# A two-layer attention and feed-forward kernel: weight transform moved into a routed stage, input and output in four parts, feed-forward loops written out

## The chip, the cores and the metric

The kernel runs on one core of a Trainium2 chip. The time is the device time of one execution in microseconds (us), the median of several runs. Engines: PE (TensorE, matrix products; PEld is its weight load), DVE (VectorE), ACT (ScalarE), POOL (GpSimd), SP (SyncE, which here only issues DMAs). Every engine runs its own list of instructions in order; semaphores tie the lists together.

## The reference

The input has 2 x 1024 tokens of 256 channels, all float32. Five stages that matter here follow each other, each adding to the residual `X`:

- layer 0: attention with 16 heads (input normed twice), a feed-forward with 8 routed experts of which each token takes 2, and a shared one; then a wide attention with one head, and the same routed feed-forward again;
- layer 1: causal attention with 16 heads, then a dense feed-forward; causal attention with 32 query and 8 key heads, then the same dense feed-forward again.

The dense feed-forward of layer 1 is, cut to its core:

```
h = silu(xn @ W1.T) * (xn @ W3.T)        # 1024 hidden channels
y = fwht(h) @ W2.T                       # fwht: normalized Walsh-Hadamard transform of length 1024
X = X + y
```

As the transform is linear and symmetric, the kernel applies it once to the 1024 x 256 matrix `W2.T` instead of to `h`, and keeps the result in DRAM as `down`.

## The kernel before, in words

`build` (L2334) keeps the whole residual `X` in SBUF (128 partitions x 16 tiles x 256 channels). Work is cut into phases (class `Phase`, L40). At a phase's end its semaphores are cleared and all engines meet in a barrier (L64), so nothing of one phase overlaps the next. In order:

1. `setup` (L225): POOL makes an identity matrix and two masks.
2. `hadamard_down` (L2005), named `had`: SP loads the 1 MB of down weights and, behind them, all 2 MB of `X` (L2020, L2021). DVE builds a 128 x 128 Hadamard matrix in 7 levels of an add and a subtract (L2038, L2039), then does 3 levels over the eight 128-row blocks of the weights (L2048, L2049; 128 x 1024 elements each). PE multiplies the two in plain float32 (4 matmuls, L2057), ACT scales (L2064), SP stores 1 MB to `down` (L2023) and waits for that store and for `X`.
3. Layer 0: `normed` `a0_n` (L243), the projections `a0_p`, attention `a0_at`, out projection, then `routed_ffn` `m0` (L1511), wide attention `b0`, `routed_ffn` `m1`.
4. Layer 1: `a1`, `gated_ffn` `f0` (L1260), `b1`, `gated_ffn` `f1`.
5. `store` (L2324): one DMA of 2 MB from `X` to the output, and a wait for it.

Names in the profile have their digits left out (`a_n_xt` is `a0_n_xt` or `a1_n_xt`).

`normed` takes 16 tiles in two groups: tiles 0 to 3, then 4 to 15. For each group DVE does `bn_stats` (L314), small steps with two square roots on ACT, and then the even tiles' scaling (L336), while ACT scales the odd ones (L371). PE turns the tiles in four chunks (L351), ACT rounds (L389), DVE takes the rest (`lows`, L308), after all of its scaling. Beside it SP loads the projection weights and POOL multiplies in the gains and cuts them in two parts (L116, L120, L122).

`routed_ffn` runs one list of STEPS = 73 software-pipelined steps, the same on PE, ACT and DVE. Steps 0 to 23 start the 16 token tiles of the shared expert and the gate; POOL scatters tokens by expert (indirect DMAs, L1653); from step FIRST = 24 on each step starts one of 46 blocks of 128 gathered rows. In a block step DVE does `low` (L1868), `product` (L1878), `hidden_low` (L1886), and from step ADD_AT = 56 on also one `add` (L1960) of a row gathered back by POOL (L1666). SP first queues 18 loads of cut weights (L1615), later the block loads and stores. The phase ends with the remaining adds. PE's buffers `xT` and `hp` are two of its four PSUM tiles.

`gated_ffn` does 4 chunks of 512 tokens x 8 experts (128 hidden channels each) = 32 steps n, written as a hardware loop of two trips with 16 steps each (`Fori(0, NCH // 2)`, L1365, L1380, L1467), with register-based waits. In step n PE does `hidden(n)` (12 matmuls of 512 columns) and `down(n - 2)` (12 of 256 columns, `f_py`); ACT does silu (L1386) and rounds (L1393); DVE multiplies (L1471), adds `py` to `X` (L1458) and takes the rest (L1480). At each trip's end the last two `down` and `add` are done in a drain. `py` is one buffer, so `down(n)` waits for `add(n - 1)` (L1353). DVE gives starting credits by `sem_inc` (L1400), which PE's first `hidden` waits for. SP loads experts 3 to 7 within the phase, 0 to 2 within the norm ahead; POOL cuts them.

Of the kernel before, what the change touches and what calls it, by code (L numbers as in the profile page):

```python
# [23 lines left out]
P = 128  # L24
# [170 lines left out]
def nth(n):  # L195

    return n + 1
# [45 lines left out]
def normed(nc, name, X, ident, xn, second_eps=None, gain=None, shift=None, weights=(), experts=None):  # L243
# [9 lines left out]
    with Phase(nc, name) as ph:  # L253
# [16 lines left out]
        preparation = Preparation(ph, weights)  # L270
        if experts is not None:
            experts.semaphores(ph)
        with nc.Block() as block:
            @block.sync
            def _(sp):
                if affine:
# [15 lines left out]
            def _(dve):  # L292
# [967 lines left out]
def gated_ffn(nc, name, X, xn, ident, experts, rest):  # L1260
# [6 lines left out]
    E, W1, ahead = experts.w1.shape[0], experts.w1.shape[2], experts.ahead  # L1267
    w1hi, w1lo, w2hi, w2lo = experts.w1hi, experts.w1lo, experts.w2hi, experts.w2lo
    gate_w, ghi, glo = experts.gate, None, None
    if gate_w is not None:  # L1270
        ghi, glo = experts.ghi, experts.glo
    K2 = 2 if rest else 1
    tiles = 3 if rest else 2
    UO = 64
    EX = E - 1


    RH = 3 if 2 * E % 3 == 0 else 4
    with Phase(nc, name) as ph:
        experts.semaphores(ph)  # L1280
        sg = ph.sb("sg", [P, 2, 2, CH])
        hf = ph.sb("hf", [P, 2, K2, CH])
        hhi, hlo = ph.sb("hhi", [P, RH, K2, CH], F32R), ph.sb("hlo", [P, RH, K2, CH], F32R)
        pg = [ph.psum(f"pg{u}", [P, 3, CH]) for u in range(2)]
        py = ph.psum("py", [P, TPC, D])
        zeroed = ph.sem("zeroed")
        zeros = 3 if gate_w is not None else 2
        g_full, sg_ok, h_ok, hi_ok, lo_ok, y_full, y_out = (
            ph.sem(n) for n in ("g_full", "sg_ok", "h_ok", "hi_ok", "lo_ok", "y_full", "y_out"))
        if gate_w is not None:  # L1290
            lt = ph.sb("lt", [EX, NCH, CH])
            lg = ph.sb("lg", [P, NT, EX])
            small = ph.sb("small", [P, 2, NT])
            top = ph.sb("top", [P, NT, 8])
            topi = ph.sb("topi", [P, NT, 8], mybir.dt.uint32)
            topf = ph.sb("topf", [P, NT, 2])
            number = ph.sb("number", [P, NT, EX])
            chosen = ph.sb("chosen", [P, 2, NT, EX])
            cw = ph.sb("cw", [P, NT, E])
            gcut, gmul, glt, gturn, gs, gexp = (  # L1300
                ph.sem(n) for n in ("gcut", "gmul", "glt", "gturn", "gs", "gexp"))
        with nc.Block() as block:
            @block.sync
            def _(sp):
                experts.load(sp, ahead, E)

            @block.gpsimd
            def _(pool):
                if gate_w is not None:
                    pool.memset(cw[:, :, :], 1.0).then_inc(zeroed, 1)  # L1310
                if rest:

                    pool.memset(hhi[:, :, 1, :].bitcast(F32), 0.0).then_inc(zeroed, 1)
                    pool.memset(hlo[:, :, 1, :].bitcast(F32), 0.0).then_inc(zeroed, 1)

# [3 lines left out]
            def _(pe):  # L1319
                if gate_w is not None:  # L1320

                    for c in range(NCH):
                        at = slice(c * CH, (c + 1) * CH)
                        three_terms(pe, pg[c % 2][:, c // 2, :],
                                    [((ghi[:, k, :], glo[:, k, :]), (xhi[:, k, at], xlo[:, k, at]))
                                     for k in range(KT)]).then_inc(gmul, 1)
                    pe.wait_ge(glt, NCH)
                    for t in range(NT):
                        ins = pe.transpose(pg[0][:, 2, t * EX:(t + 1) * EX], lt[:, t // TPC, (t % TPC) * P:(t % TPC + 1) * P],
                                           ident[0:EX, 0:EX])  # L1330
                    ins.then_inc(gturn, 1)

                    pe.wait_ge(gs, 1)

                def hidden(j, k):
                    n, e = 2 * E * j + k, k % E
                    at = bass.ds(2 * CH * j + CH * (k // E), CH)
                    if ahead <= k < E:
                        pe.wait_ge(experts.lo_cut, k - ahead + 1)

                    pe.wait_ge(h_ok, two_back(n))
                    for m in range(tiles):
                        cs = slice(m * P, (m + 1) * P) if m < 2 else slice(2 * P, W1)
                        ins = three_terms(pe, pg[k % 2][0:cs.stop - cs.start, m, :],
# [4 lines left out]
                def down(j, k):  # L1349
                    n, e = 2 * E * j + k, k % E  # L1350
                    pe.wait_ge(lo_ok, nth(n))

                    pe.wait_ge(y_out, nth(n))  # L1353
# [1139 lines left out]
```

## Time and profile before

| | us |
|---|---|
| median of 3 runs | 2524.82 (2523.38 to 2525.8) |
| the profiled execution | 2521.32 |
| its span, first to last instruction or DMA | 2519.6 |
| PE busy | 2163.4 (86%) |
| DVE busy | 1684.8 (67%) |
| ACT busy | 1329.8 (53%) |
| POOL busy | 371.4 (15%) |

The span is one execution; the runs' median is 3.5 us above the profiled execution's own time. Busy shares are means over phases that differ much: since a barrier stands between phases, what bounds the time is read phase by phase.

### The profile page before, as it was taken

What the parts mean: (1) busy time and instruction counts of PE and PEld (TensorE: products, weight loads), DVE (VectorE), ACT (ScalarE), POOL (GpSimd) and SP (SyncE); (2) the same over time, 40 slices, a digit from 0 to 9 for tenths busy, and PEclk for the clock granted to TensorE, in tenths of its full rate; (3) what the DMA queues carried; (4) which work ended last, traced back from release to release, by engine and by line L of the source; (5) the groups of instructions that cost most, each with busy time, mean ns of one, the idle gap of its engine ahead of it and who ended that gap; (6) DMA issues with size and microseconds to landing.
All of it is one profiled execution on the core that took longest, in us unless ns stands there. A gap on an engine that the chain in (4) does not pass through costs nothing. (4 is left out here: it accounts for less than half of the span.)

```text
span 2519.6 us, 40505 instructions
## 1 busy us (share of the span) xinstructions
PE 2163.4 (86%) x13236; PEld 1255.7 (50%) x13236; DVE 1684.8 (67%) x4564; ACT 1329.8 (53%) x2768; POOL 371.4 (15%) x416
## 2 busy tenths in 40 slices
PE   3779999988983897993789997997899999999797
PEld 2422333327882776892533334786433333333686
DVE  4489999927555544655588874556788888883655
ACT  2626777775552333562536675334276676676332
POOL 2340101003323100423120003201100000000400
PEclk7758999998995998996879998998699999999899
DMA  2255534215441002552544420101211000000100
GB/s 86 67 104 157 78 56 96 48 71 202 144 138 49 1 0 103 192 152 79 128 52 53 53 28 22 32 0 33 66 19 18 17 18 17 18 15 1 51 1 33
DMA packets 114583, 157.36 MB, mean 62 GB/s; under 512 B 25672, under 2 KB 87624, under 8 KB 113000
## 3 DMA queue, kind: packets, MB, share of 16 engines
q1 hardware_dynamic: 108248, 138.18, 22.6%
q0 software_dynamic: 6144, 16.79, 2.1%
q8 instruction: 102, 1.67, 0.3%
q14 instruction: 89, 0.73, 0.1%
HBM read 101.86 MB, written 57.49 MB: 63 GB/s over the span
## 5 line engine op out<-in xcount | busy, mean ns | idle before, releaser
L1092 ACT ACTIVATE a_at_PR<-a_at_s 128x512 f32<-128x512 f32 (+3 forms) x896 | 439.0, 555 | 209.7 <-PE a_at_s L1004 159.1
L1117 DVE TENSOR_REDUCE a_at_mxp<-a_at_s 128x1 f32<-128x512 f32 x640 | 405.0, 683 | 42.5 <-PE a_at_s L989 40.9
L1092 ACT ACTIVATE b_at_PR<-b_at_s 128x512 f32<-128x512 f32 (+3 forms) x768 | 342.9, 490 | 145.1 <-PE b_at_s L1008 99.6
L1114 DVE CUSTOM_DVE_ANT_0 b_at_junk<-b_at_s,b_at_mask 128x128 bf16<-128x128 f32 (+3 forms) x512 | 237.9, 486 | 51.8 <-PE b_at_s L989 36.0
L1023 PE MATMUL a_at_o<-a_at_PR,a_at_VS 128*32 128x512 f32 (+3 forms) x1792 | 218.2, 559 | 0.1
L989 PE MATMUL a_at_s<-a_at_K,a_at_Q 99*128 99x512 bf16 (+1 forms) x560 | 203.8, 374 | 6.2 <-DVE a_at_mxp L1114 3.5
L1117 DVE TENSOR_REDUCE b_at_mxp<-b_at_s 128x1 f32<-128x512 f32 x256 | 175.8, 687 | 29.1 <-PE b_at_s L989 28.0
L1004 PE MATMUL a_at_s<-a_at_Q,a_at_K 99*128 99x512 bf16 (+3 forms) x560 | 189.0, 357 | 5.3 <-ACT a_at_PR L1092 5.1
L1023 PE MATMUL b_at_o<-b_at_PR,b_at_VS 128*32 128x512 f32 (+3 forms) x1536 | 163.6, 498 | 0.1
L989 PE MATMUL b_at_s<-b_at_K,b_at_Q 99*128 99x512 bf16 (+1 forms) x480 | 153.1, 339 | 9.8 <-DVE b_at_mxp L1114 6.2
L989 PE MATMUL a_at_s<-a_K,a_Q 99*128 99x512 bf16 (+1 forms) x336 | 137.1, 427 | 17.2 <-PEq L64 11.3
L1004 PE MATMUL b_at_s<-b_at_Q,b_at_K 99*128 99x512 bf16 (+1 forms) x480 | 147.2, 326 | 0.3 <-ACT b_at_PR L1092 0.3
L989 PEld LDWEIGHTS a_at_s<-a_at_K,a_at_Q 99*128 99x128 bf16 x560 | 54.8, 98 | 165.6 <-DVE a_at_mxp L1117 89.7
L1114 DVE CUSTOM_DVE_ANT_0 a_at_junk<-a_at_s,a_at_mask 128x128 bf16<-128x128 f32 (+3 forms) x256 | 118.7, 485 | 23.6 <-PE a_at_s L989 17.2
L1004 PE MATMUL a_at_s<-a_Q,a_K 99*128 99x512 bf16 (+2 forms) x336 | 118.5, 365 | 0.7 <-ACT a_at_PR L1092 0.5
L1386 ACT ACTIVATE f_sg<-f_pg 128x512 f32<-128x512 f32 x64 | 38.3, 599 | 141.3 <-PE f_pg L220 141.3
L1471 DVE TENSOR_TENSOR f_hf<-f_sg,f_pg 128x512 f32<-128x512 f32 x64 | 44.0, 688 | 99.2 <-ACT f_sg L1386 99.2
L989 PEld LDWEIGHTS b_at_s<-b_at_K,b_at_Q 99*128 99x128 bf16 x480 | 46.5, 98 | 124.3 <-DVE b_at_mxp L1114 64.3
L220 PE MATMUL f_pg<-f_xhi,f_e_w1hi 128*128 x256 | 101.8, 398 | 7.3 <-DVEq L1400 7.3
L1008 PE MATMUL b_at_s<-b_at_mask_kq,b_at_ident_bf 128*128 128x128 bf16 x512 | 106.6, 221 | 0.0
L220 PE MATMUL m_hp<-m_whi,m_xhi 128*128 (+1 forms) x248 | 94.0, 379 | 13.1 <-DVE m_xlo L1868 9.3
L989 PE MATMUL b_at_s<-b_K,b_Q 99*128 99x512 bf16 (+3 forms) x288 | 95.1, 358 | 9.8 <-DVE b_at_mxp L1114 5.8
(355 smaller groups left out, 4982.9 us busy)
## 6 DMA issues: line engine op xcount, KB each, us to landing
m_xb<-xs SPq DMA_DIRECT2D x92, 128.0 KB
ys<-m_ysb SPq DMA_DIRECT2D x92, 128.0 KB, 1.7
cuts<-a_at_w_cut SPq DMA_DIRECT2D x9, 1232.0 KB, 5.4
m_whi<-cuts SPq DMA_DIRECT2D x18, 616.0 KB, 14.5
m_wlo<-cuts SPq DMA_DIRECT2D x18, 616.0 KB, 15.5
a_at_Q<-q SPq DMA_DIRECT2D x60, 128.0 KB
a_at_K<-k SPq DMA_DIRECT2D x60, 128.0 KB
q<-a_p_q SPq DMA_DIRECT2D x48, 128.0 KB, 1.8
```

What stands on the lines that cost most here:

```text
L220: last = pe.matmul(out, a, b, start=start and n == 0 and m == 0, stop=stop and n == len(pairs) - 1 and m == 2)
L989: pe.matmul(s1[:, bank1(q, n), 0:cols], Q[u][0:ROWS, h, qt * P:(qt + 1) * P], K[u][0:ROWS, h % kh, kc * CH:kc * CH + cols], start=True, st ...
L1004: ins = pe.matmul(s2[:, bank, q0:CH], K[u][0:ROWS, h % kh, kt * P:(kt + 1) * P], Q[u][0:ROWS, h, c * CH + q0:(c + 1) * CH], start=True, st ...
L1008: ins = pe.matmul(s2[:, bank, q0:q0 + P], ident_bf[:, :], mask_kq[:, :], start=False, stop=True)
L1023: ins = pe.matmul(o[32 * h:32 * h + 32, c, q0:CH], VS[u][:, kt, h % kh, :], PR[:, n % 4, h, q0:CH], start=kt == 0, stop=n in ends)
L1092: act.activation(PR[:, n % 4, h, q0:CH], s2[:, bank2(q, n, h), q0:CH], ACT.Exp, scale=scale).then_inc(p_ready, 1)
L1114: dve.tensor_tensor_reduce(junk[:, bank, 0:cols], s1[:, bank, 0:cols], mask[:, CH - cols:CH], 1.0, NEG, ALU.add, ALU.max, to).then_inc(s1_ ...
L1117: dve.tensor_reduce(to, s1[:, bank, 0:cols], AX.X, ALU.max).then_inc(s1_free, 1)
L1386: ins = act.activation(sg[:, h, 0, :], pg[h][:, 0, :], ACT.Silu)
L1471: ins = dve.tensor_tensor(hf[:, h, 0, :], sg[:, h, 0, :], pg[h][:, 1, :], ALU.mult)
```

## The change

- `hadamard_down` and `store` are gone as phases.
- `normed` takes `source`: for `a0_n` SP first issues four loads of 512 KB of `X` (tiles 0 to 3, 4 to 7, ...), then the weights' loads. DVE waits for each part ahead of its first `bn_stats`.
- `routed_ffn` takes `transform`, for `m0` alone. SP queues the load of the raw down weights behind the 18 cut-weight loads. DVE does the 21 instructions of the transform (a copy, 14 on the 128 x 128 matrix, 6 on 128 x 1024), one in each of the steps 28 to 48, after `hidden_low` and ahead of `add`. After its last step PE does the 4 float32 matmuls into `xT` and `hp`, ACT scales each of the 4 results, and SP, after its last block store, stores `down` and waits for it. Five semaphores are added.
- `gated_ffn` is written out: 32 steps in a row with constant waits, no trips, no credits, `py` in two buffers (`down(n)` waits for `add(n - 2)`), each `add` waits for the one before. For `f1` SP stores each of the four chunks of `X` (512 KB) as soon as its last `add` is done, and waits for all four.
- Code for a gate in `gated_ffn` that neither call used is removed.

The diff, cut to what runs:

```diff
 def normed(...):
+                if source is not None:
+                    rows = source.rearrange("b (n p) d -> p (b n) d", p=P)
+                    for c in range(NCH):
+                        at = slice(c * TPC, (c + 1) * TPC)
+                        sp.dma_start(X[:, at, :], rows[:, at, :]).then_inc(x_in[c], 16)
...
                     for t in range(a, b):
+                        if source is not None and t % TPC == 0:
+                            dve.wait_ge(x_in[t // TPC], 16)
                         ins = dve.bn_stats(stats[:, t, :], X[:, t, :])
...
 def gated_ffn(...):
-        py = ph.psum("py", [P, TPC, D])
+        py = [ph.psum(f"py{u}", [P, TPC, D]) for u in range(2)]
...
                 experts.load(sp, ahead, E)
+                if out is not None:
+                    rows = out.rearrange("b (n p) d -> p (b n) d", p=P)
+                    for c in range(NCH):
+                        sp.wait_ge(y_out, (c + 1) * E)
+                        ts = slice(c * TPC, (c + 1) * TPC)
+                        sp.dma_start(rows[:, ts, :], X[:, ts, :]).then_inc(stored, 16)
+                    sp.wait_ge(stored, 16 * NCH)
...
-                pe.sem_inc(y_full, RH)
-                with pe.Fori(0, NCH // 2) as j:
-                    for k in range(2 * E):
-                        hidden(j, k)
-                        if k >= 2:
-                            down(j, k - 2)
-                    down(j, 2 * E - 2)
-                    down(j, 2 * E - 1)
+                def down(n):
+                    e = n % E
+                    pe.wait_ge(lo_ok, n + 1)
+                    if n >= 2:
+                        pe.wait_ge(y_out, n - 1)
+                    for t in range(TPC):
+                        ts = slice(t * P, (t + 1) * P)
+                        ins = three_terms(pe, py[n % 2][:, t, :],
+                                          [((hhi[:, n % RH, ts], hlo[:, n % RH, ts]), (w2hi[:, e, 0, :], w2lo[:, e, 0, :]))])
+                    ins.then_inc(y_full, 1)
+                for n in range(N):
+                    hidden(n)
+                    if n >= 2:
+                        down(n - 2)
+                down(N - 2)
+                down(N - 1)
...
 def routed_ffn(...):
+            tw = [ph.sb(f"tw{u}", [P, NB, D]) for u in range(2)]
+            th = [ph.sb(f"th{u}", [P, P]) for u in range(2)]
+            BUTTERFLIES_AT = FIRST + 4
...
+                if transform is not None:
+                    sp.dma_start(tw[0][:, :, :], raw.rearrange("(k p) n -> p k n", p=P)).then_inc(t_loaded, 16)
...
+                if transform is not None:
+                    sp.wait_ge(t_scaled, 4)
+                    sp.dma_start(out.rearrange("k o p n -> p (k o) n"), tw[0][:, :, :]).then_inc(t_stored, 16)
+                    sp.wait_ge(t_stored, 16)
...
+                if transform is not None:
+                    pe.wait_ge(t_step, 1 + 2 * 7 + 2 * 3)
+                    pe.wait_ge(mul_ok, NT + DYN)
+                    for q in range(NB // 2):
+                        pe.matmul((xT, hp)[q // 2][:, q % 2, :], th[1][:, :], tw[1][:, 2 * q:2 * q + 2, :],
+                                  start=True, stop=True).then_inc(t_mul, 1)
...
+                def butterfly(n):
+                    if n:
+                        dve.wait_ge(t_step, 1 + 2 * ((n - 1) // 2))
+                    if n == 0:
+                        dve.tensor_copy(th[0][:, :], ident[:, :]).then_inc(t_step, 1)
+                        return
+                    level, low = divmod(n - 1, 2)
+                    if n == 15:
+                        dve.wait_ge(t_loaded, 16)
...
+                    dve.tensor_tensor(c[:, :, low, :], a[:, :, 0, :], a[:, :, 1, :],
+                                      (ALU.add, ALU.subtract)[low]).then_inc(t_step, 1)
...
+                    if transform is not None and BUTTERFLIES_AT <= i < BUTTERFLIES_AT + 21:
+                        butterfly(i - BUTTERFLIES_AT)
...
-        hadamard_down(nc, "had", ident, i["ffn_w2"], down, i["L0_attn_a_x"], X)
         for phase in [*layer0(), *layer1()]:
             phase()
-        store(nc, X, out)
```

## Rows read from the trace of the kernel before

**Rows 1.** The page, part 1: busy time, share, instructions.

```profile
PE 2163.4 (86%) x13236; PEld 1255.7 (50%) x13236; DVE 1684.8 (67%) x4564; ACT 1329.8 (53%) x2768; POOL 371.4 (15%) x416
```

**Rows 2.** Timeline, transform phase: start, duration, engine, line, instruction, idle before.

```profile
3.34 0.23 DVE L2038 TENSOR_TENSOR had_h<-had_h 128x64 f32<-128x64 f32 x1
...
8.84 1.23 DVE L2048 TENSOR_TENSOR had_w<-had_w 128x1024 f32<-128x1024 f32 x1 [2.77 <-DMA had_w<-in_ffn_w]
...
16.05 6.73 PE L2057 MATMUL had_acc<-had_w,had_h 128*128 128x512 f32 x8 [16.05 <-DVE had_w L2049]
...
24.72 0.37 SPq L2023 DMA_DIRECT2D down<-had_out  x1
```

**Rows 3.** Windows: length; PE, PEld, DVE, ACT, POOL busy; clock, DMA share, GB/s.

```profile
4.00:5.00 1.00, 0.00 (x0) 0.00 (x0) 0.90 (x6) 0.32 (x1) 0.00 (x0) 1.00 0.41 104
...
13.00:14.00 1.00, 0.00 (x0) 0.00 (x0) 0.97 (x2) 0.00 (x0) 0.00 (x0) 1.00 0.77 245
```

**Rows 4.** DMA issues, first 40 us: count, size, us from issue to landing.

```profile
down<-had_out SPq DMA_DIRECT2D x1, 1024.0 KB, 4.5
```

**Rows 5.** Timeline of the first norm, `a0_n`.

```profile
30.06 1.41 DVE L314 BATCH_NORM_STATS2 a_n_stats<-X 128x6 f32<-128x256 f32 x4 [14.06 <-PEq L64]
...
34.68 4.01 DVE L314 BATCH_NORM_STATS2 a_n_stats<-X 128x6 f32<-128x256 f32 x12
35.14 3.18 POOL L116 TENSOR_TENSOR a_w_stage<-a_w_stage,a_w_gain 128x256 f32<-128x256 f32 x4 [32.83 <-DMA a_wo_stage<-in_L_attn_a_Wo]
...
39.93 3.42 POOL L122 TENSOR_TENSOR a_w_lo<-a_w_stage,a_w_hi 128x1536 fp32r<-128x1536 f32 x1
...
40.49 2.89 DVE L324 TENSOR_TENSOR a_n_rstd<-a_n_rstd 128x12 f32<-128x12 f32 x1
...
45.40 2.02 DVE L336 TENSOR_SCALAR a_n_xt<-X,a_n_mv,a_n_rstd 128x256 f32<-128x256 f32 x6
```

**Rows 6.** Timeline of the last norm, the same six scalings.

```profile
2354.90 3.83 DVE L336 TENSOR_SCALAR f_n_xt<-X,f_n_mv,f_n_rstd 128x256 f32<-128x256 f32 x6
```

**Rows 7.** Windows in `m0`.

```profile
615.00:620.00 5.00, 4.29 (x31) 3.76 (x29) 4.54 (x22) 2.75 (x9) 2.16 (x2) 1.00 0.37 146
...
680.00:700.00 20.00, 20.00 (x148) 19.33 (x146) 10.33 (x28) 12.64 (x37) 0.00 (x0) 1.00 0.40 123
```

**Rows 8.** Timeline in `m0`: a block step, POOL's first gather, the last add.

```profile
694.16 0.42 DVE L1868 TENSOR_TENSOR m_xlo<-m_xT,m_xhi 128x256 fp32r<-128x256 f32 x1 [0.84 <-ACT m_xhi L1777]
...
702.97 0.97 POOL L1666 DMA_INDIRECT m_back<-ys,m_slot  x1 [45.14 <-DMA ys<-m_ysb]
...
772.61 0.48 DVE L1960 SCALAR_TENSOR_TENSOR X<-m_back,m_cw,X 128x256 f32<-128x256 f32 x1 [0.78 <-DMA m_back<-ys,m_slot]
```

**Rows 9.** Timeline of `f1`: start of the phase, first drain.

```profile
2366.69 0.38 SPq L163 DMA_DIRECT2D f_e_st<-in_ffn_w  x1
...
2367.23 0.79 PE L220 MATMUL f_pg<-f_xhi,f_e_w1hi 128*128 x1 [3.63 <-DVEq L1400]
...
2434.41 0.36 PE L220 MATMUL f_py<-f_e_w2hi,f_hhi 128*128 128x256 f32 x1 [1.41 <-DVE X L1458]
```

**Rows 10.** Windows of `f1`: each trip of the loop, its drain left out.

```profile
2367.20:2433.00 65.80, 65.77 (x360) 57.36 (x360) 37.58 (x44) 20.09 (x33) 16.39 (x20) 0.97 0.10 31
...
2439.00:2502.90 63.90, 63.90 (x362) 56.09 (x360) 37.20 (x45) 19.06 (x31) 0.00 (x0) 1.00 0.00 0
```

**Rows 11.** Timeline of the last drain and the output's store.

```profile
2504.28 0.68 DVE L1480 TENSOR_TENSOR f_hlo<-f_hf,f_hhi 128x512 fp32r<-128x512 f32 x1
...
2506.21 1.23 DVE L1458 TENSOR_TENSOR X<-f_py,X 128x1024 f32 x1 [1.25 <-PE f_py L220]
...
2509.28 1.23 DVE L1458 TENSOR_TENSOR X<-f_py,X 128x1024 f32 x1 [1.84 <-PE f_py L220]
2511.26 0.39 SPq L2330 DMA_DIRECT2D out<-X  x1
```

**Rows 12.** DMA issues of the last 20 us.

```profile
out<-X SPq DMA_DIRECT2D x1, 2048.0 KB, 7.5
```

More of the change, by code:

```diff
@@ L240, in _, with normed @@
                                        pattern=[[-sign, P]], channel_multiplier=sign).then_inc(built, 1)
-def normed(nc, name, X, ident, xn, second_eps=None, gain=None, shift=None, weights=(), experts=None):
+def normed(nc, name, X, ident, xn, second_eps=None, gain=None, shift=None, weights=(), experts=None,
+           source=None):
     xhi, xlo = xn
@@ L1257, in _, with gated_ffn @@
                 summed(NT - 1)
-def gated_ffn(nc, name, X, xn, ident, experts, rest):
+def gated_ffn(nc, name, X, xn, experts, out=None):
     xhi, xlo = xn
-    E, W1, ahead = experts.w1.shape[0], experts.w1.shape[2], experts.ahead
+    E, ahead = experts.w1.shape[0], experts.ahead
     w1hi, w1lo, w2hi, w2lo = experts.w1hi, experts.w1lo, experts.w2hi, experts.w2lo
[L1269 to L1278, printed above, removed]
+    N, RH = NCH * E, 4
     with Phase(nc, name) as ph:
         experts.semaphores(ph)
[L1281 to L1284, printed above, removed]
-        py = ph.psum("py", [P, TPC, D])
[L1286 to L1301, printed above, removed]
+        sg, hf = ph.sb("sg", [P, 2, CH]), ph.sb("hf", [P, 2, CH])
+        hhi, hlo = ph.sb("hhi", [P, RH, CH], F32R), ph.sb("hlo", [P, RH, CH], F32R)
+        pg = [ph.psum(f"pg{u}", [P, 2, CH]) for u in range(2)]
+        py = [ph.psum(f"py{u}", [P, TPC, D]) for u in range(2)]
+        g_full, sg_ok, h_ok, hi_ok, lo_ok, y_full, y_out, stored = (
+            ph.sem(n) for n in ("g_full", "sg_ok", "h_ok", "hi_ok", "lo_ok", "y_full", "y_out", "stored"))
         with nc.Block() as block:
@@ L1319, in _, with hidden @@
             def _(pe):
[L1320 to L1344, printed above, removed]
+                def hidden(n):
+                    c, e = n // E, n % E
+                    at = slice(c * CH, (c + 1) * CH)
+                    if ahead <= n < E:
+                        pe.wait_ge(experts.lo_cut, n - ahead + 1)
+                    if n >= 2:
+                        pe.wait_ge(h_ok, n - 1)
+                    for m in range(2):
+                        cs = slice(m * P, (m + 1) * P)
+                        ins = three_terms(pe, pg[n % 2][:, m, :],
                                           [((w1hi[:, e, q, cs], w1lo[:, e, q, cs]), (xhi[:, q, at], xlo[:, q, at]))
@@ L1489 @@
+                add(N - 2)
+                add(N - 1)
 NE = 8
@@ L1821, in _ @@
                         act.activation(ex[:, :, :], ex[:, :, :], ACT.Exp).then_inc(exped, 1)
+                if transform is not None:
+                    for q in range(NB // 2):
+                        act.wait_ge(t_mul, q + 1)
+                        act.activation(tw[0][:, 2 * q:2 * q + 2, :], (xT, hp)[q // 2][:, q % 2, :].rearrange(
+                            "p (k n) -> p k n", k=2), ACT.Copy, scale=float(NB * P) ** -0.5).then_inc(t_scaled, 1)
             @block.vector
```

232 lines of the change are left out of this document (48 added, 184 removed).

## The prediction

> **What bounds the kernel now.** I read the page's busy shares first [rows 1]: PE is at 86% of the span, so most of the time is matrix work that this change leaves alone. The gain can only come from stretches in which PE stands idle or the phase does something else. So I read the timeline at the places the diff touches: the first 55 us, the drains of the two dense stages, and the end. In the transform phase the reader sees one chain without overlap: the DMA lands, DVE works, PE starts at 16.05, ACT follows, and SP issues the store at 24.72 [rows 2]; only then does the first norm start, at 30.06 [rows 5]. In `f1` PE is busy in the whole of each trip (63.90 of 63.90 us) [rows 10], and idle 1.41 us twice in each drain, because the single `py` buffer makes `down` wait for the `add` before it [rows 9]. At the end the output leaves in one DMA after the phase [rows 11]. For what the change adds I read the windows and the timeline of `m0` [rows 7, 8].
>
> The sum below is made against the profiled execution: span 2519.6, own time 2521.3 us. The three runs' median is 2524.8, 3.5 above it; I take differences from the trace and apply them to the median.
>
> **Start: the transform phase goes.** The norm's DVE work starts at 30.06 now [rows 5]. Afterwards its phase starts where `had` started, about 3.0, and waits for the first 512 KB of `X`. When does that land? The first DVE instruction on the raw weights starts at 8.84, when 1 MB issued at 3.0 has landed [rows 2]. At some 350 GB/s (1 MB more takes 7.5 - 4.5 = 3.0 us [rows 4, 12]) half a MB less is 1.5 us less: 7.3. The other way, by extending 4.5 us for 1 MB and 7.5 for 2 MB down to 3.0 us for 512 KB, it is 6.0; but traffic there begins only within the slice 4 to 5 [rows 3], slower than that. I take 7.0, nearer to the row of the same place. The ends are 6.0 and, if the four parts share the engines evenly and land together, about 11.2. Shift: 30.06 - 7.0 = 23.1 us.
>
> Are the other parts on time? Group 1's statistics start 34.68 - 30.06 = 4.6 us after group 0's [rows 5], so at 11.6, and take 4.0. 2 MB at 350 GB/s from about 4.7 are through at 10.7, landed by 11.2. No wait.
>
> The weights of the projection now queue behind `X`. The bytes in front (1 MB raw weights and 2 MB `X` before, 2 MB `X` and 1 MB projection weights after) are the same 3 MB, and that burst ended in the slice 13 to 14 [rows 3]; I take 14.3 for the landing. POOL then starts its cutting at 14.3 instead of 35.14 [rows 5], which is 2.2 us later than the rest of the norm's shift. It has about 10 us to do and the norm some 17 left, so POOL does not end last. But it meets DVE elsewhere. Now a subtraction of POOL (39.93, 3.42 us) holds a DVE instruction on 12 numbers for 2.89 us, which costs some 0.2 otherwise: 2.7 us lost [rows 5]. After the change that subtraction runs at 14.3 + (39.93 - 35.14) = 19.1 to 22.5. DVE, not held at that small instruction, would start its six scalings at 45.40 - 23.1 - 2.7 = 19.6, right inside it. In the last norm the same six took 3.83 instead of 2.02 us beside POOL's cutting [rows 6], so they can be held. Held until 22.5 and working 2.02 they end at 24.5, against 47.42 - 23.1 = 24.3 without any change of place: 0.2 lost. If a second, shorter POOL subtraction holds them again, as in the last norm (1.8), it is 2.0. If nothing holds them, 2.7 are won. I take 0.9 lost, nearer to the two rows that show a hold.
>
> The Trainium skill, page "SBUF — State Buffer", section "Who interferes with whom", says that VectorE and GpSimd share one pair of SBUF ports under an exclusive lock for the whole instruction. This case's trace agrees with the 2.89 us. By this rule the hold moves and does not vanish, and the start brings 22.2; without it, it would bring 25.8.
>
> Start: 23.1 - 0.9 = 22.2 us won; ends 18 and 26.
>
> **The transform within `m0`.** Five additions.
> - DVE: one copy and 14 instructions of 0.23, six of 1.23 [rows 2]: 0.2 + 3.2 + 7.4 = 10.8 us of DVE work. Before `low`, DVE is idle 0.84 us in a block step [rows 8]; `butterfly` stands in that gap. The 15 small ones fit. Each of the six large ones overruns it by 0.4 at most, in its own step. `low(n)` is needed by PE's `hidden(n)` only a step later, after a whole `hidden` and `down`, so I count 0. In 680 to 700, where the large ones fall, PE is busy 20.00 of 20 us and DVE 10.33 [rows 7]. Queued behind each on DVE: `low`, `product`, `hidden_low`, and PE and ACT behind these. If the cover is gone: 6 x 1.23 = 7.4 us.
> - The wait for the raw weights (in step 43): the 18 weight loads are through in the slice 615 to 620, where the DMA share falls to 0.37 [rows 7], and 1 MB takes about 3 us more. Step 43 comes at about 686. 0. What it can delay is the first scatter by a fraction of 3 us, while later ones follow POOL's own pace: 0 to 1; I take 0.
> - POOL: it issues no gather before 702.97, idle for 45 us ahead of it [rows 8]; the large instructions are over at about 698. 0.
> - The tail: PE's last `down` is over at about 748, the last add at 772.61 + 0.48 [rows 8]. PE's matmuls took 6.73 us [rows 2], ACT's last piece about 0.6, the store 4.5 [rows 4]: 748 + 11.8 = 760, 13 us before the add chain ends. Hidden. SP's wait has nothing behind it; its block stores stand ahead of it. The store shares DMA engines with gathers that POOL issues at its own pace; a late gather is caught up, except the last, which comes after it. If the cover were gone: up to 4.5.
> - Five more semaphores to clear and one more DMA issue: 0.2 lost.
>
> `m0`: 0.2 lost; ends 0 and 8.
>
> **Dense stages.** Per stage:
> - The middle drain: two idles of 1.41 [rows 9] become step 16's `hidden`, which PE does anyway: 2.8 won. What is late next is nothing: with PE continuous, DVE and ACT are as in the trips, 37 and 19 of 64 us busy [rows 10].
> - The start: PE's first matmul starts at 2367.23, 0.54 after SP's first issue at 2366.69, released by DVE's credit [rows 9]. Without it about 0.05: 0.5 won.
> - The last drain: `down(30)` need not wait for `add(29)`: it starts 1.4 earlier and is done before the rest of step 31 (`hlo`) at 2504.28 + 0.68 = 2504.96 [rows 11], on which `down(31)` now waits. From the release of a `down` to the start of its `add` it is, in the drain before, from `hlo`-time 2504.4 (the end of `add(29)`) to 2506.21: 1.8. So the last `add` starts at 2506.8 instead of 2509.28: 2.5 won.
>
> Each stage: 2.8 + 0.5 + 2.5 = 5.8; two: 11.6. Ends 9 and 12.5. Written-out code is longer; the first trip runs through code never executed before, and takes 65.80 against 63.90 us at a clock of 0.97 against 1.00 with PE busy throughout [rows 10], so I charge the fetch of instructions nothing.
>
> **The end.** The last `add` ends at 2508.0. SP's store of the last 512 KB is issued at once, without the phase change that stands between 2510.51 and 2511.26 [rows 11] (0.75). It lands after 3.0 instead of 7.5 us [rows 4, 12]; the three parts before went out at least 33 us earlier. The close after the landing (2519.6 - 2511.26 - 7.5 = 0.84) stays. 2508.0 + 0.1 + 3.0 + 0.84 = 2511.9. Against 2519.6 that is 7.7, of which 2.5 is counted: 5.2 won, ends 4.5 and 5.7.
>
> **Sum.** 22.2 - 0.2 + 11.6 + 5.2 = 38.8. Own time of a profiled execution 2521.3 - 38.8 = 2482.5; median 2524.8 - 38.8 = 2486.0.
>
> **Rivals.**
> 1. *DVE sets the pace of six block steps in `m0`.* For it: each large instruction is longer than the gap; PE has no idle time there, so any lateness is kept. Against it: DVE is at half load and `low` has a step of slack. 7.4 us more: 2493.4. Chance 0.08.
> 2. *The parts of `X` land together.* For it: all four are queued within 2 us on one queue. Against it: the raw weights landed at 8.84 with 2 MB queued behind them, of a burst that ran to nearly 14. The norm starts at 11.2 and not at 7.0: 2490.2. Chance 0.10.
> 3. *POOL's hold on DVE vanishes in the first norm.* For it: the places move against each other by 2.2 us. Against: [rows 6]. 0.9 + 2.7 = 3.6 less: 2482.4. Chance 0.15.
> 4. *Slower: the granted clock stays at its lower level in the dense stages.* The first trip starts at the lower level (clock 0.97 in its window); at 1.2 GHz a step of about 4.2 us (12 + 12 matmuls) would take up to 8.4. From 38.8 / 4.2, about 9 of the 64 steps on, the change loses; were one stage of 32 steps low, it costs 134 us: 2620. Against: PE gets more continuous work, and in the continuous trip the clock is 1.00 [rows 10]. Chance 0.02.
> 5. *The change doesn't do what it says*: something else makes PE drain between chunks, the norm waits for all DMAs, and little is left. There is no such wait in the diff. Within 0.2% of before: 0.01.
>
> The forecast's own case: 0.64. A difference of 0.2% is about what a measurement of this kernel tells from no change, 5 us. Cases 1 to 3 and mine lie all below 2520: faster 0.97, same 0.01, slower 0.02. The range: my terms' ends and rivals 1 to 3 give 2479 to 2494.
>
> **What would show it.** DVE's first `bn_stats` at 7.0 (6.0 or 11 would name the landing), POOL's first instruction at 14.3, one DVE scaling in the norm held for some 3 us; the norm's end 22 us earlier than now. In `m0` the length of the phase unchanged within 1 us, PE 20.0 of 20 in the middle. In `f0` and `f1` no idle of PE in the middle, one of about 0.6 us before the last `down`, and the whole stage 5.8 shorter. The last store 3.0 from issue to landing. A prediction below 20 or above 27 us for the start, or a longer `m0`, would make it wrong.

## The result, and the profile after

The changed kernel takes 2485.51 us (median of 4 runs, 2485.02 to 2486.92), the kernel before 2524.1 in 4 runs beside it: ratio 0.985, 95% interval 0.9833 to 0.9867. Forecast were 2486.0 us and 38.8 us of gain; 38.6 came. Timed again on another chip (below) the gain was 34.4, and over all runs of this study it is 36.4 (before 2522.6, median of 30 runs; after 2486.15, median of 8). So the gain was forecast some 2 us too large, and that the time was met to half a microsecond is luck: the three runs that the forecast started from had a median of 2524.8, which is 2.2 above the median of the thirty, and the two errors cancel. The profiled execution of after took 2486.92 us, span 2485.2; the two single profiled executions, before and after, differ by 34.4.

The page of after, part 1 (busy time, share, instructions). Against [rows 1] all the engines have the work that they had; PE's share rises because the span around it shrank.

```profile
PE 2160.1 (87%) x13236; PEld 1255.6 (51%) x13236; DVE 1683.3 (68%) x4564; ACT 1326.3 (53%) x2768; POOL 371.2 (15%) x416
```

**The start.** Timeline of after (start, duration, engine, line, instruction, idle before), to be read against [rows 2, 5]:

```profile
3.03 2.08 SPq L283 DMA_DIRECT2D X<-in_L_attn_a_x  x4
...
7.00 1.40 DVE L324 BATCH_NORM_STATS2 a_n_stats<-X 128x6 f32<-128x256 f32 x4 [7.00 <-DMA X<-in_L_attn_a_x]
11.63 4.01 DVE L324 BATCH_NORM_STATS2 a_n_stats<-X 128x6 f32<-128x256 f32 x12
14.51 3.18 POOL L116 TENSOR_TENSOR a_w_stage<-a_w_stage,a_w_gain 128x256 f32<-128x256 f32 x4 [12.19 <-DMA a_wo_stage<-in_L_attn_a_Wo]
17.75 1.50 POOL L120 CAST a_w_hi<-a_w_stage 128x1536 fp32r<-128x1536 f32 x1
17.95 1.32 DVE L336 TENSOR_SCALAR a_n_var_eps<-a_n_rstd 128x12 f32<-128x12 f32 x1
19.33 3.42 POOL L122 TENSOR_TENSOR a_w_lo<-a_w_stage,a_w_hi 128x1536 fp32r<-128x1536 f32 x1
19.62 0.23 DVE L338 RECIPROCAL a_n_rstd<-a_n_root 128x12 f32<-128x12 f32 x1 [0.35 <-ACT a_n_root L375]
19.88 2.88 DVE L339 TENSOR_TENSOR a_n_rstd<-a_n_rstd 128x12 f32<-128x12 f32 x1
23.24 2.97 DVE L346 TENSOR_SCALAR a_n_xt<-X,a_n_mv,a_n_rstd 128x256 f32<-128x256 f32 x6
...
34.07 0.77 PE L220 MATMUL a_p_pq<-a_xhi,a_w_hi 128*128 128x512 f32 x1 [3.14 <-PEq L64]
```

DVE starts at 7.00 and goes on to the other three parts without a wait. POOL comes in at 14.51. Two DVE instructions on 12 numbers last 1.32 and 2.88 us, each beginning just behind one of POOL's; without company they take some 0.2. Not every DVE instruction is held: the `reciprocal` at 19.62 begins behind the same subtraction and takes 0.23 us, and the twelve statistics at 11.63 take 4.01 us beside POOL's multiplication, as in [rows 5]. The first projection starts at 34.07. In the profile of before it is at 55.41:

```profile
55.41 0.47 PE L220 MATMUL a_p_pq<-a_xhi,a_w_hi 128*128 128x512 f32 x1 [3.12 <-PEq L64]
```

**The transform in the routed stage.** Timeline of `m0`, after, at one of the six large butterflies, at the tail and at the last add; then the window over all six (length; busy time of PE, PEld, DVE, ACT, POOL; clock, DMA share, GB/s), against [rows 7, 8]:

```profile
664.28 1.22 DVE L1883 TENSOR_TENSOR m_tw<-m_tw 128x1024 f32<-128x1024 f32 x1
665.42 0.42 DVE L1781 TENSOR_TENSOR m_xlo<-m_xT,m_xhi 128x256 fp32r<-128x256 f32 x1
...
725.86 1.88 PE L1665 MATMUL m_xT<-m_tw,m_th 128*128 128x512 f32 x4
727.57 1.88 PE L1665 MATMUL m_hp<-m_tw,m_th 128*128 128x512 f32 x4
730.11 0.37 SPq L1532 DMA_DIRECT2D down<-m_tw  x1
...
750.41 0.48 DVE L1892 SCALAR_TENSOR_TENSOR X<-m_back,m_cw,X 128x256 f32<-128x256 f32 x1 [0.83 <-DMA m_back<-ys,m_slot]
```

```profile
657.00:677.00 20.00, 20.00 (x149) 19.44 (x148) 17.06 (x37) 12.71 (x38) 0.00 (x0) 1.00 0.40 121
```

`low` has no idle ahead of it any more where a large butterfly stands before it, DVE is busy 17.06 of 20 us, and PE keeps its 20.00. The stage takes 189.0 us instead of 189.5. The tail's matmuls and the store are through long before the last add of the stage at 750.41.

**Dense stage and end.** Timeline of `f1`, after, against [rows 9, 11]:

```profile
2342.83 0.38 SPq L163 DMA_DIRECT2D f_e_st<-in_ffn_w  x1
...
2342.87 0.77 PE L220 MATMUL f_pg<-f_xhi,f_e_w1hi 128*128 128x512 f32 x1 [3.14 <-PEq L64]
...
2477.67 0.68 DVE L1368 TENSOR_TENSOR f_hlo<-f_hf,f_hhi 128x512 fp32r<-128x512 f32 x1
...
2478.41 0.38 PE L220 MATMUL f_py<-f_e_w2hi,f_hhi 128*128 128x256 f32 x1 [0.48 <-DVE f_hlo L1368]
2480.13 1.23 DVE L1358 TENSOR_TENSOR X<-f_py,X 128x1024 f32<-128x1024 f32 x1 [0.65 <-PE f_py L220]
2481.39 0.37 SPq L1297 DMA_DIRECT2D out<-X  x1
```

PE starts 0.04 us behind SP's first issue instead of 0.54. One idle of 0.48 us is left ahead of the last `down`; its releaser is `hlo`, no longer the `add`. From the last `add`'s end to the end of the span it is 2485.2 - 2481.36 = 3.8 us, before 2519.6 - 2510.51 = 9.1.

### The profile page after: what moved, and what is told of

It reads as the page before. It is cut to its first block and busy times, and to the rows that moved or that the text cites. A ratio compares the mean times of both kernels' runs of the same rounds, so it can differ in the third digit from the quotient of the medians.

```text
span 2485.2 us, 40281 instructions
## 1 busy us (share of the span) xinstructions
PE 2160.1 (87%) x13236; PEld 1255.6 (51%) x13236; DVE 1683.3 (68%) x4564; ACT 1326.3 (53%) x2768; POOL 371.2 (15%) x416
## 5 line engine op out<-in xcount | busy, mean ns | idle before, releaser
L1127 DVE TENSOR_REDUCE b_at_mxp<-b_at_s 128x1 f32<-128x512 f32 x256 | 175.8, 687 | 30.8 <-PE b_at_s L999 27.6
L220 PE MATMUL f_pg<-f_xhi,f_e_w1hi 128*128 128x512 f32 x256 | 102.2, 399 | 6.3 <-PEq L64 6.3
L220 PE MATMUL m_hp<-m_whi,m_xhi 128*128 (+1 forms) x248 | 94.7, 382 | 12.3 <-DVE m_xlo L1781 10.8
## 6 DMA issues: line engine op xcount, KB each, us to landing
m_wlo<-cuts SPq DMA_DIRECT2D x18, 616.0 KB, 10.3
```

Of the source, the lines that this page charges most:

```text
L220: last = pe.matmul(out, a, b, start=start and n == 0 and m == 0, stop=stop and n == len(pairs) - 1 and m == 2)
L1127: dve.tensor_reduce(to, s1[:, bank, 0:cols], AX.X, ALU.max).then_inc(s1_free, 1)
```

## Experiments

Most of these differ by a few microseconds, and the time of one kernel spreads by about as much, so I read them by stage: from the first instruction of a stage to the first of the next. The table has these lengths in us, good to 0.1, from the profiled executions ("start": from 0 to the first projection; "norm": the part of it from DVE's first statistics on). The last row is each execution's span.

| | before | before_ again | ffn_ only | ffn_only_ again | start_ only | start_only_ again | after | after_ again | one_ load | one_ store | single_ py | double_ butterfly | pool_ late | pool_late_ again |
|---|---|---|---|---|---|---|---|---|---|---|---|---|---|---|
| start | 55.4 | 54.0 | 55.0 | 54.2 | 34.7 | 33.9 | 34.1 | 34.3 | 37.1 | 34.5 | 33.9 | 34.3 | 30.3 | 30.2 |
| norm | 25.3 | 25.3 | 25.4 | 25.7 | 27.6 | 26.9 | 27.1 | 27.2 | 25.3 | 27.4 | 26.9 | 27.2 | 23.2 | 23.2 |
| `m0` | 189.5 | 190.4 | 189.1 | 190.6 | 189.6 | 188.8 | 189.0 | 190.3 | 190.2 | 190.4 | 189.9 | 197.2 | 190.0 | 190.4 |
| `b0` | 213.5 | 214.9 | 215.3 | 215.9 | 214.5 | 215.2 | 216.4 | 215.6 | 214.9 | 215.1 | 215.9 | 215.8 | 211.9 | 211.7 |
| `f0` | 144.1 | 143.9 | 138.3 | 138.3 | 145.1 | 143.8 | 138.7 | 139.1 | 139.2 | 138.6 | 141.2 | 138.4 | 139.3 | 138.7 |
| `f1` to the end | 152.3 | 153.4 | 146.6 | 147.4 | 154.6 | 152.9 | 142.3 | 142.2 | 142.3 | 146.8 | 143.9 | 141.3 | 141.4 | 141.4 |
| span | 2519.6 | 2521.7 | 2505.8 | 2513.1 | 2502.8 | 2497.5 | 2485.2 | 2486.6 | 2486.8 | 2490.2 | 2488.4 | 2492.2 | 2476.3 | 2475.7 |

### The kernel before, again: how far do stages move by themselves?

Edit: none.

> The kernel before, unchanged, profiled a second time. The two profiles compared so far differ by 34.4 us in span, the medians by 38.6. Wide attention b0, which the change does not touch, took 213.5 us (777.2 to 990.7) before and 216.4 after (755.0 to 971.4). Theory: stages differ by 1 to 3 us from one execution to the next because TensorE's granted clock falls and rises at other places in them; then b0 here lies anywhere in 213 to 217, and every other stage within 1 us of the first profile. Rival: the change itself lengthens b0; then b0 is 213.5 within 0.3 here too.

Measured: 2523.47 us. `b0`, which the change doesn't touch, is 213.5 in one execution of this same kernel and 214.9 in the other, within the expected 213 to 217. That every other stage would stay within 1 us was too narrow: the start moved by 1.4 (DVE's first statistics begin at 28.7 instead of 30.06) and `f1` by 1.1. A difference of 1 to 2 us in one stage of one profile thus needs no edit to explain it. It also puts the 34.4 us between the first two profiles in its place: `b0` at 213.5 and 216.4 takes 2.9 of them, and that stage has the same code in both.

### The start alone

```diff
-def gated_ffn(nc, name, X, xn, experts, out=None):   # of after
+def gated_ffn(nc, name, X, xn, ident, experts, rest):  # of before, with its loop
...
+        store(nc, X, out)      # output again in one DMA, in its own phase
```

> The change's first half alone: input in four parts in the first norm, transform within m0; the dense stages as two-trip loops and the separate store phase as before. Theory (terms add up): the first norm's DVE starts at 7.0, the projections at about 34.0 instead of 55.4, m0 keeps its 189 us; median 21.5 to 22.5 us below before (ratio 0.991). Rival (the written-out stages carry most of it, or the transform costs m0 something that the profile of one run hides): under 15 us, with m0 over 191 us. b0: 213 to 217 by the clock theory; 216.4 if moving the stages in time by 22 us is what lengthens it.

Measured: 2504.26 us, 0.9925 of before (0.9907 to 0.9942), 18.3 us less than the 2522.54 beside it. The projections start at 34.7. The expected 21.5 to 22.5 us missed, as the median is 3 to 4 short of it; `m0` kept its length.

> Only the start and the transform in the routed stage are changed, dense stages and the last store as before. Theory: 21 us below the kernel before (the projections start 20 to 21 us earlier, nothing is given back); the 18.3 us of the first timing were spread of few runs. Rival: some 3 us are given back in later stages, 18 us again.

Measured: 2503.64 us, 0.9929 (0.9916 to 0.9943), again 18.3 less: not the expected 21, but what its rival named. Over the nine runs of both it is 18.6 less than before's thirty. The stages show 20.4: start 54.0 to 55.4 in the four traces with the old start (mean 54.65), 33.9 to 34.7 in the seven that keep the new one with POOL and the load as they are (mean 34.2). Medians and stages thus differ by 1.8 us. The one candidate that both profiles show is the stage of the attention's output matrix between `a0` and `m0`, 20.5 and 20.8 us in this kernel and 19.4 to 19.6 in all others. Why it is longer here was not tried; that stays open.

This kernel also shows that the place of POOL's hold in the first norm is not fixed. In its first trace, and in that of one_store, the cast holds an earlier instruction (0.91 us at 18.41), and L336 begins 0.18 us behind the subtraction and takes that hold whole:

```profile
19.38 3.43 POOL L122 TENSOR_TENSOR a_w_lo<-a_w_stage,a_w_hi 128x1536 fp32r<-128x1536 f32 x1
19.56 3.27 DVE L336 TENSOR_SCALAR a_n_var_eps<-a_n_rstd 128x12 f32<-128x12 f32 x1
```

The norm is 27.6 and 27.4 us long there, against 26.9 to 27.2 in the five traces in which the hold falls as in after.

### The dense stages alone

```diff
-def gated_ffn(nc, name, X, xn, ident, experts, rest):  # of before
+def gated_ffn(nc, name, X, xn, experts, out=None):      # of after, out=None: store phase stays
```

> The dense stages written out alone, with py in two buffers and without the credits; transform phase at the start and whole store phase at the end as before. Theory: each stage 5.8 us shorter (two idles of 1.41 in the middle gone, 0.5 at the start, 2.5 in the last drain): 11.6 us, ratio 0.9954. Rival (written-out code costs instruction fetch, or TensorE's clock eats it): the pace of a step is above 4.18 us or PE idles within a stage, and less than 8 us remain.

Measured: 2509.34 us, 0.9949 (0.9932 to 0.9967), 13.2 less.

> Only the dense stages are changed, start, transform phase and last store as before. Theory: two stages of 5.8 us, 11.6 us below the kernel before, so that with start_only's 21 and the 5 us of the end the parts make up the 38 us of the whole. Rival: f1 brings a microsecond or two more than f0, 13 us again.

Measured: 2511.63 us, 0.9958 (0.9944 to 0.9973), 10.3 less; nine runs of both together 11.9 less. The stages say the same: `f0` 144.2 to 138.3 (5.9), `f1` with the old store 153.3 to 147.0 (6.3), means of the four and the two traces. So 11.6 was right within what can be told. The halves give 18.6 + 11.9 = 30.5 of the whole's 36.4; of the missing 5.9 the end is 5.2 (by stages, below), and the 0.7 left is less than these medians can tell.

### The output in one DMA

```diff
-                    for c in range(NCH):
-                        sp.wait_ge(y_out, (c + 1) * E)
-                        ts = slice(c * TPC, (c + 1) * TPC)
-                        sp.dma_start(rows[:, ts, :], X[:, ts, :]).then_inc(stored, 16)
-                    sp.wait_ge(stored, 16 * NCH)
+                    sp.wait_ge(y_out, NCH * E)
+                    sp.dma_start(rows, X[:, :, :]).then_inc(stored, 16)
+                    sp.wait_ge(stored, 16)
```

> The changed kernel with its output stored in one DMA of 2 MB from the dense stage itself, after the last add, instead of four of 512 KB. It keeps the saving of the phase change (0.75). Theory: the DMA lands 7.5 us after issue instead of 2.9 to 3.0, all of it on the path: the time from the last add's end to the end of the span is 8.5 instead of 3.9 us, 4.6 more. Rival (the early stores disturb nothing but the last one costs as much as it must, since the fixed part dominates): under 3 us more.

Timeline of this kernel, its last two rows:

```profile
2480.54 1.23 DVE L1356 TENSOR_TENSOR X<-f_py,X 128x1024 f32<-128x1024 f32 x1 [0.65 <-PE f_py L220]
2481.79 0.39 SPq L1295 DMA_DIRECT2D out<-X  x1
```

Its span ends at 2490.2, 8.4 us after the issue; in after it is 3.8. The 4.6 us are the quarter size alone. The phase change that goes too is the rest of the forecast 5.2.

### The input in one DMA

```diff
-                    for c in range(NCH):
-                        at = slice(c * TPC, (c + 1) * TPC)
-                        sp.dma_start(X[:, at, :], rows[:, at, :]).then_inc(x_in[c], 16)
+                    sp.dma_start(X[:, :, :], rows).then_inc(x_in[0], 16)
```

> The changed kernel with the input loaded in one DMA of 2 MB, and DVE's first statistics waiting for all of it. Theory: DVE starts when 2 MB have landed, at 11.0 to 11.4 instead of 7.0; but POOL's cutting still starts at 14.5, so DVE's chain meets it elsewhere: the projections start 3 to 4.5 us later than at 34.0. Rival (the four parts land nearly together anyway): DVE starts below 8.5.

Timeline of this kernel:

```profile
11.75 1.41 DVE L322 BATCH_NORM_STATS2 a_n_stats<-X 128x6 f32<-128x256 f32 x4 [11.75 <-DMA X<-in_L_attn_a_x]
...
14.69 3.18 POOL L116 TENSOR_TENSOR a_w_stage<-a_w_stage,a_w_gain 128x256 f32<-128x256 f32 x4 [12.38 <-DMA a_wo_stage<-in_L_attn_a_Wo]
...
15.88 1.01 DVE L337 TENSOR_TENSOR a_n_rstd<-a_n_rstd 128x4 f32<-128x4 f32 x1
...
17.81 1.87 DVE L344 TENSOR_SCALAR a_n_xt<-X,a_n_mv,a_n_rstd 128x256 f32<-128x256 f32 x2
...
19.60 4.00 DVE L322 BATCH_NORM_STATS2 a_n_stats<-X 128x6 f32<-128x256 f32 x12
19.61 3.44 POOL L122 TENSOR_TENSOR a_w_lo<-a_w_stage,a_w_hi 128x1536 fp32r<-128x1536 f32 x1
```

DVE starts at 11.75, a little behind the expected 11.0 to 11.4 and 4.7 us later than in after, near the 11.2 that rival 2 gave for the parts' landing together: four parts on one queue did not land together. The projections come only 2.9 later (37.1 against the mean of 34.2), a little less than the expected 3 to 4.5. POOL's long subtraction now falls beside the twelve statistics, which it does not hold (4.00 us, in after 4.01), and the norm takes 25.3 instead of 27.1. In this one trace the split of the load is worth 3 us and not 4.7.

### One `py` buffer in the written-out loop

```diff
-        py = [ph.psum(f"py{u}", [P, TPC, D]) for u in range(2)]
+        py = [ph.psum("py0", [P, TPC, D])]
...
-                    if n >= 2:
-                        pe.wait_ge(y_out, n - 1)
+                    if n >= 1:
+                        pe.wait_ge(y_out, n)
```

> The changed kernel with py as one buffer: down(n) waits for add(n-1) as before, all else written out. Theory: in the continuous run a down never waits for it, so the middle of the stage stays without idle; only the last drain gets its two waits back. f0 and f1 are 2.4 to 2.5 us longer each than in the change. Rival (the second buffer is what keeps PE continuous): idles of 1.4 us at other places, stage 5 us longer or more.

Timeline of `f1`'s last drain, this kernel:

```profile
2478.55 0.35 PE L220 MATMUL f_py<-f_e_w2hi,f_hhi 128*128 128x256 f32 x1 [1.41 <-DVE X L1358]
2480.24 1.23 DVE L1358 TENSOR_TENSOR X<-f_py,X 128x1024 f32<-128x1024 f32 x1 [1.24 <-PE f_py L220]
...
2481.61 0.35 PE L220 MATMUL f_py<-f_e_w2hi,f_hhi 128*128 128x256 f32 x1 [1.41 <-DVE X L1358]
```

The two idles of 1.41 of [rows 9] are back, but once, at the very end. In the middle of the stage PE has none (from 2340 to 2480 us it waits for an `add` once, which is the first row above), so there it is the writing-out that removes them, and the second buffer brings the 2.5 at the last drain (`f0` 141.2 against 138.7, `f1` 143.9 against 141.3 to 142.3).

### Large butterflies twice: how much cover does `m0` have?

Each of the six large butterflies is done twice with the same values, each with its own wait.

```diff
+                    if level >= 7:
+                        for r in range(REPEATS):
+                            dve.tensor_tensor(c[:, :, low, :], a[:, :, 0, :], a[:, :, 1, :],
+                                              (ALU.add, ALU.subtract)[low]).then_inc(t_twice, 1)
+                            twice[0] += 1
+                            dve.wait_ge(t_twice, twice[0])
```

> The changed kernel with each of the six large butterfly instructions of m0 done twice: 2.4 us of DVE in each of six steps of about 2.2 us in which DVE already has 1.2 of other work. It measures how far the cover reaches. Theory: DVE has 3.6 us of work in a step of 2.2, so it becomes the bound in six steps: 6 x (3.6 - 2.2) = 8.4 us less the slack of about one step (1 to 2 us): m0 6 to 8 us longer. The single ones cost nothing since 1.2 + 1.2 = 2.4 exceeds the step by 0.2 at most, which the slack takes. Rival (DVE is far from the path in these steps, adds later catch up since gathers set the pace): m0 under 3 us longer.

Timeline of this kernel in `m0`, and a window over its large butterflies:

```profile
667.30 1.22 DVE L1886 TENSOR_TENSOR m_tw<-m_tw 128x1024 f32<-128x1024 f32 x1
668.55 1.23 DVE L1890 TENSOR_TENSOR m_tw<-m_tw 128x1024 f32<-128x1024 f32 x1
669.69 0.42 DVE L1782 TENSOR_TENSOR m_xlo<-m_xT,m_xhi 128x256 fp32r<-128x256 f32 x1
...
670.25 0.42 PE L220 MATMUL m_hp<-m_whi,m_xhi 128*128 x1 [0.61 <-DVE m_xlo L1782]
```

```profile
667.00:677.00 10.00, 7.55 (x53) 6.73 (x53) 9.90 (x17) 4.88 (x14) 0.00 (x0) 1.00 0.30 94
```

`m0` takes 197.2 us, 7.4 more than the 189.8 that the other new ones have on the mean: six times 1.23. DVE is busy 9.90 of 10 us and PE waits for `low` (0.61 before `m_hp`). All of the added DVE time shows. So, within the 1 us or so by which `m0` moves by itself, the cover in those steps is used up by the change itself: the 10.8 us are free, and another 1.2 us in such a step is not. Rival 1 missed by little.

### POOL's subtractions after the norm's scalings

```diff
             pool.wait_ge(self.cut, done + 1)
+            if held is not None:
+                pool.wait_ge(held, NT // 2)
             pool.tensor_tensor(w.lo[:, :, :], w.stage[:, :, :], f(w.hi[:, :, :]), ALU.subtract)
...
-                preparation.cut_all(pool)
+                preparation.cut_all(pool, scaled[0])
```

> The changed kernel with one wait added in POOL's cutting of weights in every attention norm: POOL's subtraction (the low parts) waits until DVE has scaled all its eight even tiles. In a0_n, DVE was held 1.32 us by POOL's cast, 2.88 by the 3.42 us subtraction, and the six scalings took 2.97 instead of 2.02 beside the second one. Theory (the port pair is held by POOL's instruction): the holds of 2.9 and 0.9 go, the six scalings end 3.5 to 4 us earlier, POOL ends at 26 to 27, still ahead of the norm's end, and the projections start at 30 to 31 instead of 34.0. In the other norms with POOL work up to 1.5 us each. Whole kernel 3 to 6 us faster than the change. Rival (the DVE instructions are slow for another reason, for example the wait for semaphores): the 2.88 us stays and the norm is no shorter. Second rival: the hold moves to the lows, which then meet POOL's subtraction: under 2 us.

Measured: 2478.3 us, 0.9824 of before (0.981 to 0.9837), 7.2 below the changed kernel's first timing, where 3 to 6 were expected; the projections start at 30.3, as expected. Timeline of this kernel, first norm:

```profile
17.83 1.50 POOL L120 CAST a_w_hi<-a_w_stage 128x1536 fp32r<-128x1536 f32 x1
18.03 1.32 DVE L338 TENSOR_SCALAR a_n_var_eps<-a_n_rstd 128x12 f32<-128x12 f32 x1
...
19.96 0.17 DVE L341 TENSOR_TENSOR a_n_rstd<-a_n_rstd 128x12 f32<-128x12 f32 x1
...
20.25 2.02 DVE L348 TENSOR_SCALAR a_n_xt<-X,a_n_mv,a_n_rstd 128x256 f32<-128x256 f32 x6
...
22.42 3.44 POOL L124 TENSOR_TENSOR a_w_lo<-a_w_stage,a_w_hi 128x1536 fp32r<-128x1536 f32 x1 [3.10 <-DVE a_n_xt L348]
```

The instruction of L341 is the one that took 2.88 in after (L339 there), and the scalings take 2.02 instead of 2.97. The cast stays where it was, and so does its hold of 1.32. The norm is 3.9 us shorter than in after.

### The changed kernel and this one on the same chip

> The changed kernel again, to be timed on one chip beside its two halves and the variant with the later cutting. If a chip only adds a constant, its difference to the kernel before is 38 to 39 us again, about 2485. It is the measure for the other three of this group.

> The changed kernel with POOL's second cutting held back until the first half of the norm's scalings is done, beside the changed kernel on the same chip. Theory: the stretch from DVE's start to the projection is 3.9 us shorter (23.2 against 27.1 us in the profiles) and nothing else changes, so the time is 3.9 us below the changed kernel. Rival: all 7 us that lay between the two medians are its own, 7 us below. Other rival: the earlier difference was the chip's, 0 to 1 us below.

Measured: 2487.51 us for the changed kernel (0.9858, 0.9842 to 0.9874), 34.4 below the kernel before where 38 to 39 were expected, and 2477.21 for the other (0.9819, 0.9806 to 0.9832). The two intervals don't meet, so it beats both kernels; the difference is 10.3 us here and 8.5 over all runs. None of the three values expected of it (3.9, 7, 0 to 1) named it. The function is shared: every norm that cuts weights got the wait, the first of `b0` too. Timeline of after in `b0`:

```profile
763.24 2.68 DVE L329 TENSOR_SCALAR b_n_var_eps<-b_n_mv 128x12 f32<-128x12 f32 x1
...
766.53 1.28 DVE L342 SCALAR_TENSOR_TENSOR b_n_shifts<-b_n_mv,b_n_rstd 128x12 f32<-128x12 f32 x1
...
778.27 0.79 PE L220 MATMUL b_work<-b_xhi,b_w_hi 128*128 x1 [3.66 <-DVEq L2121]
```

and the same three in the kernel with the later cutting:

```profile
761.13 0.17 DVE L331 TENSOR_SCALAR b_n_var_eps<-b_n_mv 128x12 f32<-128x12 f32 x1
...
761.92 0.17 DVE L344 SCALAR_TENSOR_TENSOR b_n_shifts<-b_n_mv,b_n_rstd 128x12 f32<-128x12 f32 x1
...
772.34 0.79 PE L222 MATMUL b_work<-b_xhi,b_w_hi 128*128 x1 [3.70 <-DVEq L2123]
```

2.51 + 1.11 = 3.6 us less in these two rows. What counts is the length of each norm, from its first statistics to the first matmul behind it. The first norm of `a0` falls from 27.2 (mean of the seven traces with POOL and the load as they are) to 23.2, and the other three, against the mean of all twelve other traces: `b0` 22.8 to 19.5, layer 1's `a1` 27.8 to 27.5, `b1` 20.0 to 19.3. That is 4.0 + 3.3 + 0.3 + 0.7 = 8.3, which agrees with the 8.5 over all runs. In `a1` two held rows of after (0.49 and 1.28 us at 1172.24 and 1173.34) would promise 1.4, but the norm is only 0.3 shorter: time that a row loses is not always time that the stage loses. The kernel before loses these too (in `b0` the first of the two took 1.94).

## Why the prediction came out, point by point

- **DVE's start, 7.0.** Measured 6.99 to 7.12 in every kernel that loads in parts. The estimate by the row of the same place was the right one of the two. But the other end of that difference, 30.06, is one execution's: three more traces with the old start have 28.5 to 29.6. The shift is 22.2 on the mean and not 23.1.
- **POOL's hold, 0.9 lost.** This step failed in place and in size. It said that DVE, "not held at that small instruction, would start its six scalings" inside the subtraction. It was held at a small instruction again. In after the cast ahead had held another for 1.32, which the step left out, and that brought the next one behind the subtraction's start; in the two traces named under start_only the subtraction itself held L336, for 3.27. The scalings were held as well, by the second subtraction (2.97 for 2.02), which the step named as a possibility. On the means of the traces the norm takes 27.2 for 25.4, 1.8 lost instead of 0.9. Together the start brought 20.4, not 22.2; the ends 18 and 26 held it, and it lies inside the prediction's own mark of 20 to 27. What stands by that is that the old phase left the path; where and how long POOL would hold DVE was wrong.
- **`m0`, 0.2 lost.** The four stages without the transform average 189.9, those with it (double_butterfly left out) 189.8: no loss that can be told. The reason was right, the margin thinner than the prediction's "a step of slack" suggests. One term was mis-sized at no cost: PE's matmuls ran from 725.86 to 729.45, 3.6 us for the eight instead of 6.73 [rows 2]. The windows grant a clock of 1.00 in both places; the difference that the trace does show is what PE did ahead of them, busy 25.48 of 25.80 us in `m0` (window below) and idle for 16.05 in the transform phase. Whether that is the cause was not tried. The store ran beside gathers, and one of these came late: DVE sat idle 3.31 us ahead of the add at 735.39, where the add in that place had waited 0.78 us before. The adds that had gathered behind it then ran back to back, and the last one was not late.
- **Dense stages, 11.6.** By stage 5.9 or 5.5 (`f0`, against ffn_only's two or all nine new ones) and 6.3; by the halves' medians 11.9. All three parts show: 0.04 instead of 0.54 us at the start, none of the two idles in the middle, 0.48 ahead of the last `down` (0.6 forecast).
- **The end, 5.2.** Span's end 3.8 us after the last `add` instead of 9.1: 5.3, of which 4.6 by the quarter's size. Between stages it is 147.0 with the old store and 141.8 with the new (mean of six traces, 141.3 to 142.3): 5.2.
- **Sum.** 20.4 + 0.1 + 11.8 + 5.2 = 37.5 by stages, 36.4 by medians, 38.8 forecast. The start is 1.8 short, half of it POOL and half the single execution from which it was read; the other terms came 0.5 better. The 1.1 between stages and medians is not resolved.
- **Rivals.** One large DVE instruction per step is covered and two are not, so rival 1 is out, narrowly. Rival 2 is out by one_load. Rival 3 (the hold vanishes) is out: it grew. pool_late shows what it would have brought, 3.9 in the first norm. Rival 4 is out by the windows below. Rival 5 is out by the two halves.

Windows of after, in the columns of [rows 10]: `m0` ahead of the tail's matmuls, then `f1`.

```profile
700.00:725.80 25.80, 25.48 (x186) 24.36 (x186) 17.39 (x46) 15.57 (x46) 4.71 (x5) 1.00 0.40 123
2342.90:2347.00 4.10, 4.10 (x10) 3.23 (x11) 0.00 (x0) 1.21 (x1) 0.27 (x1) 0.50 0.58 171
2347.00:2407.00 60.00, 60.00 (x336) 52.56 (x335) 36.10 (x43) 18.47 (x30) 15.83 (x20) 0.99 0.10 31
2407.00:2417.00 10.00, 10.00 (x60) 8.82 (x59) 5.32 (x7) 2.89 (x5) 0.00 (x0) 1.00 0.01 2
```

In `f1` the first 4.10 us run at 0.50, which is the lower of the two levels (1.2 GHz); PE had stood idle ahead of it, 3.14 us by the row at 2342.87. Then the clock is up and stays. The last window has the place where the middle drain was: PE 10.00 of 10.

## What to carry to other kernels

Read a term that is a difference of two starts from more than one execution where there is one, or give it the spread of a stage that nothing changes (1 to 2 us here); three runs' median can be 2 us off as well. When a chain is moved against another engine's work, list all instructions of that engine beside the new place, the casts too, and go through the small instructions of the chain one by one: a hold falls on the first that begins behind it and is of a kind that is held, however short it is. And look for the hold in every place that the same helper makes: ordering POOL's subtractions behind the scalings brought 4.0 us where I was looking and 4.3 us in norms that the change had left alone. Judge such a gain by the length of the stage and not by the sum of the held rows.

## What the runs showed of the hardware

- A DVE instruction on 12 numbers that begins behind a POOL subtraction of 3.42 us lasts until that has ended (2.88 us, 0.17 when POOL comes later). POOL's cast does the same to a DVE instruction with a single input (1.32 us). The prediction had counted on subtractions only. `reciprocal` (0.23 us at 19.62) and the statistics (4.00 us beside a subtraction of 3.44 in one_load) are not held.
- The Trainium skill, page "SBUF — State Buffer", section "Who interferes with whom", says that DVE instructions with two SBUF inputs, and `tensor_scalar` in a two-port mode, contend with GpSimd, that the one issued first has the shared ports for its whole length, and that issue order decides who blocks. The trace agrees: L339 has two inputs (2.88 us), L336 is a `tensor_scalar` (1.32 us), and both began after POOL's instruction. That L336 was in such a mode is not shown by any row.
- Of four loads of 512 KB queued within 2.08 us on one queue the first had landed at 7.0, and DVE waited for none of the others; one of 2 MB lands at 11.75. The last 512 KB of the output and the end behind it take 3.8 us from the issue, 2 MB take 8.4.
- `b0` lies between 213.5 and 216.4 us where its code is the same. In the shortest PE is busy 171.67 us at a mean granted clock of 0.89, in the longest 173.59 us at 0.88; so 1.9 of the 2.9 us are in PE's busy time, and the clock moves the way that would explain them. Why it does is not shown.
